# A fused attention and feed-forward kernel: half of the tokens prepared later, and a new order of instructions on every engine

## The diff under test

Before the loop only token tiles 0 to 3 are normalised, transposed and split. Tiles 4 to 7 are transposed between the first projections, into the banks `ps_pv` and `ps_o` (the list `ps_x`), and the instructions that read their tokens wait for them. The statistics of the second half stay ahead of the loop; its scales are computed after the low parts of tiles 0 to 3. The waits for the bias rows move to the first GELU and the first sums of the feed-forward output. The order of every engine's loop is another one. The number of slots gets a name, SLOTS, and stays 2. No arithmetic is added or removed. In the helpers `% 2` becomes `% SLOTS`. The diff, cut; of the orders mostly the new lines are shown:

```diff
@@ names @@
+SLOTS = 2
...
@@ banks @@
+        ps_x = ps_s + [ps_pv, ps_o, ps_pv, ps_o]
...
@@ swap @@
-                after(sp, rope_done, n - 1)
-                sp.dma_start(rope_sin[0:64, n % 2, :], part[64:128, n % 2, :]).then_inc(swap_landed[n % 2], 16)
-                sp.dma_start(rope_sin[64:128, n % 2, :], part[0:64, n % 2, :]).then_inc(swap_landed[n % 2], 16)
+                after(sp, rope_done, n - SLOTS + 1)
...
@@ SyncE, order @@
             for turn in range(15):
+                store(turn - 7, 5)
+                load_w2(turn - 1, 1)
+                load_w2(turn - 1, 2)
+                load_x_again(turn - 1, 0)
                 load_w1(turn - 1, 0)
+                load_w2(turn - 1, 3)
+                transpose_prob(turn - 1, 0, 0)
+                transpose_prob(turn - 1, 0, 1)
+                swap(turn - 1, "K1")
+                if turn > 0:
+                    load_codes(turn, 3)
+                    load_codes(turn, 4)
+                swap(turn - 1, "Q4")
+                if turn > 0:
+                    load_codes(turn, 5)
+                swap(turn - 1, "Q5")
                 if turn > 0:
                     load_codes(turn, 6)
                     load_codes(turn, 7)
...
@@ SyncE, order @@
+                swap(turn - 1, "Q7")
+                if turn > 0:
+                    load_codes(turn, 8)
+                load_w1(turn - 1, 1)
+                transpose_prob(turn - 1, 2, 0)
+                if turn > 0:
+                    load_codes(turn, 9)
                 if turn + 1 > 0:
+                    load_codes(turn + 1, 0)
                     load_codes(turn + 1, 1)
                 transpose_prob(turn - 1, 2, 1)
+                store(turn - 7, 7)
                 swap(turn, "K0")
+                load_w1(turn - 1, 2)
+                store(turn - 6, 0)
+                swap(turn, "Q0")
+                swap(turn, "Q1")
+                transpose_prob(turn - 1, 3, 0)
+                store(turn - 6, 1)
+                load_w1(turn - 1, 3)
+                store(turn - 6, 2)
+                swap(turn, "Q2")
+                load_w2(turn, 0)
+                load_x_again(turn - 1, 1)
                 if turn + 1 > 0:
                     load_codes(turn + 1, 2)
+                transpose_prob(turn - 1, 3, 1)
+                store(turn - 6, 3)
+                store(turn - 6, 4)
+                swap(turn, "Q3")
...
@@ GpSimd @@
+                nc.gpsimd.tensor_tensor(lo, rot[:, n % SLOTS, :], hi, ALU.subtract).then_inc(rope_lo, 1)
+
+
+            def normalise_tokens(g, t):
+                if g:
+                    return
                 pool.wait_ge(ln_step, SHIFT_STEP[t // 4])
                 nc.gpsimd.tensor_scalar(acc[:, t, :], yacc[:, t, :], rstd[:, t:t + 1], shift[:, t:t + 1],
                                         ALU.mult, ALU.add).then_inc(ln_done, 1)
 
+            for t in range(TT // 2):
+                normalise_tokens(0, t)
             scale_v(0)
             split_lo_v(0)
             pool.wait_ge(table_landed, 16)
 
+            for turn in range(10):
+                normalise_tokens(turn - 1, 5)
+                rot_lo(turn - 2, "Q3")
+                scale_b(turn - 2, 1)
+                scale_b(turn - 2, 2)
+                if turn - 1 > 0:
+                    scale_v(turn - 1)
+                scale_b(turn - 2, 3)
+                split_lo_b(turn - 2, 0)
+                split_lo_b(turn - 2, 1)
+                split_lo_b(turn - 2, 2)
+                split_lo_b(turn - 2, 3)
+                rope_cos(turn - 2, "K1")
+                normalise_tokens(turn - 1, 6)
+                rope_cos(turn - 2, "Q4")
+                rope_sum(turn - 2, "K1")
+                rot_lo(turn - 2, "K1")
+                rope_cos(turn - 2, "Q5")
+                normalise_tokens(turn - 1, 7)
+                rope_sum(turn - 2, "Q4")
+                rot_lo(turn - 2, "Q4")
+                rope_cos(turn - 2, "Q6")
+                rope_sum(turn - 2, "Q5")
+                rope_sum(turn - 2, "Q6")
+                rot_lo(turn - 2, "Q5")
+                rot_lo(turn - 2, "Q6")
+                rope_cos(turn - 2, "Q7")
+                rope_sum(turn - 2, "Q7")
+                rot_lo(turn - 2, "Q7")
+                rope_cos(turn - 1, "K0")
+                if turn - 1 > 0:
+                    split_lo_v(turn - 1)
+                rope_cos(turn - 1, "Q0")
+                rope_sum(turn - 1, "K0")
+                rot_lo(turn - 1, "K0")
+                rope_sum(turn - 1, "Q0")
+                rope_cos(turn - 1, "Q1")
+                rot_lo(turn - 1, "Q0")
+                normalise_tokens(turn, 4)
+                scale_b(turn - 1, 0)
+                rope_sum(turn - 1, "Q1")
+                rot_lo(turn - 1, "Q1")
+                rope_cos(turn - 1, "Q2")
+                rope_cos(turn - 1, "Q3")
+                rope_sum(turn - 1, "Q2")
+                rope_sum(turn - 1, "Q3")
+                rot_lo(turn - 1, "Q2")
...
@@ ScalarE, gelu @@
+                if n == 0:
+                    act.wait_ge(bias_landed, 32)
...
@@ ScalarE @@
-            def xT_hi(t):
+            def xT_hi(g, t):
+                if g:
+                    return
                 act.wait_ge(xT_done, t + 1)
                 nc.scalar.activation(xnT_hi[:, :, P * t:P * t + P],
-                                     ps_s[t % 4][:, :].rearrange("p (k n) -> p k n", n=P), ACT.Copy, scale=X_SCALE
+                                     ps_x[t][:, :].rearrange("p (k n) -> p k n", n=P), ACT.Copy, scale=X_SCALE
                                      ).then_inc(xT_hi_done, 1)
...
@@ ScalarE, order @@
-            xT_hi(0)
-            xT_hi(1)
+            xT_hi(0, 0)
+            xT_hi(0, 1)
             read_v(0)
             sqrt(1)
-            xT_hi(2)
-            xT_hi(3)
+            xT_hi(0, 2)
+            xT_hi(0, 3)
             split_hi_v(0)
-            for t in range(4, TT):
-                xT_hi(t)
             act.wait_ge(qk_scale_landed, 32)
-            act.wait_ge(bias_landed, 32)
 
             for turn in range(10):
+                first_partial(turn - 1, "Q3")
+                rot_hi(turn - 1, "Q1")
+                xT_hi(turn - 1, 7)
...
@@ ScalarE, order @@
                 first_partial(turn, "K0")
+                h_split_hi(turn - 1, 1, 0)
+                read_q(turn, 0)
+                read_q(turn, 1)
                 aT_split_hi(turn - 1, 2, 0)
                 split_hi_w1(turn - 1, 0)
+                h_split_hi(turn - 1, 1, 1)
+                exps(turn - 1, 3, 0)
+                aT_split_hi(turn - 1, 2, 1)
+                exps(turn - 1, 3, 1)
                 read_q(turn, 2)
                 first_partial(turn, "Q0")
                 read_q(turn, 3)
+                read_b(turn, 0)
+                prob_hi(turn - 1, 3, 0)
                 exps(turn - 1, 3, 2)
                 exps(turn - 1, 3, 3)
                 split_hi_w1(turn - 1, 1)
+                xT_hi(turn, 4)
+                first_partial(turn, "Q1")
+                tanh(turn - 1, 3)
+                xT_hi(turn, 5)
                 prob_hi(turn - 1, 3, 1)
                 if turn + 1 > 0:
                     read_v(turn + 1)
+                tanh(turn - 1, 4)
+                rot_hi(turn, "K0")
+                tanh(turn - 1, 5)
+                read_b(turn, 1)
+                read_b(turn, 2)
+                prob_hi(turn - 1, 3, 2)
+                first_partial(turn, "Q2")
+                xT_hi(turn, 6)
+                rot_hi(turn, "Q0")
+                split_hi_w1(turn - 1, 2)
+                read_b(turn, 3)
...
@@ VectorE @@
-            def layernorm(half):
-                tiles = range(4 * half, 4 * half + 4)
+            def token_stats(half):
+                n = LN_STEPS * half
+                for t in range(4 * half, 4 * half + 4):
+                    if t % 2 == 0:
+                        dve.wait_ge(x_landed[t // 2], 16)
+                    nc.vector.bn_stats(stats[:, t, :], yacc[:, t, :]).then_inc(ln_step, 1)
+                for t in range(4 * half, 4 * half + 4):
+                    dve.wait_ge(ln_step, n + t % 4 + 1)
+                    nc.vector.bn_aggr(meanvar[:, t, :], stats[:, t, :]).then_inc(ln_step, 1)
+                dve.wait_ge(ln_step, n + 8)
+                cols = slice(4 * half, 4 * half + 4)
+                nc.vector.tensor_scalar(var_eps[:, cols], meanvar[:, cols, 1], EPS, None, ALU.add
+                                        ).then_inc(ln_step, 1)
+
+            def token_scales(half):
                 cols = slice(4 * half, 4 * half + 4)
                 n = LN_STEPS * half
                 ve, r0, r1 = var_eps[:, cols], newton[:, 0, cols], newton[:, 1, cols]
-                for t in tiles:
-                    if t % 2 == 0:
-                        dve.wait_ge(x_landed[t // 2], 16)
-                    nc.vector.bn_stats(stats[:, t, :], yacc[:, t, :]).then_inc(ln_step, 1)
-                for t in tiles:
```

(197 more changed lines are left out.)

451 lines of the change are left out of this document (124 added, 327 removed).

## The program it belongs to

```python
def attention(xn):            # b=4, s=256, hidden 512; 32 heads, 8 kv heads, head 128
    q, k, v = xn @ dequant(q), xn @ dequant(k), xn @ dequant(v)   # (codes - 8) * scale of 128 rows
    q, k = rope(q), rope(k)
    scores = q k^T * 128**-0.5 + causal mask
    return (softmax(scores) @ v) @ dequant(o)
def ffn(xn):                  # 512 -> 2048 -> 512
    return gelu(xn @ inter_w + inter_b) @ output_w + output_b
xn = layernorm(x)
return x + attention(xn) * silu(ffn(xn))
```

## The kernel as it stood

| | before |
|---|---|
| time, median of 3 | 739.11 us (736.83 to 740.79) |
| profiled execution | 738.62 us, span 736.8 us |
| granted TensorE clock, mean | 0.984 |
| TensorE busy | 674.1 us (91%) |
| VectorE busy | 615.3 us (84%) |
| ScalarE busy | 505.7 us (69%) |
| GpSimd busy | 412.1 us (56%) |

### Profiler output for the unedited kernel

One profiled execution on the slowest core, in us unless ns is written; L12 is line 12 of the kernel. 1 busy time (PEld: TensorE's weight loads), 2 busy tenths in 40 slices (PEclk: granted clock), 3 DMA queues, 4 the chain that ended last, 5 costly groups with the idle time before them and its releaser, 6 DMA issues.

```text
span 736.8 us, 14580 instructions
## 1 busy us (share of the span) xinstructions
PE 674.1 (91%) x4512; PEld 387.3 (53%) x4512; DVE 615.3 (84%) x1518; ACT 505.7 (69%) x1308; POOL 412.1 (56%) x332
## 2 busy tenths in 40 slices
PE   2588899998999989999999999999899999999895
PEld 2155464745556464754647464654546556574542
DVE  6678878797898969888798978779698998879787
ACT  3549586785958768486867859476786868578381
POOL 3674737567373855637474774638476483737500
PEclk9869999999999999999999999999999999999999
DMA  9763636625575436535385375745456442345515
GB/s 324 225 198 86 149 54 176 146 65 129 108 215 122 109 87 163 146 82 149 59 224 141 83 130 122 166 97 118 83 169 161 101 101 58 65 79 143 94 36 158
DMA packets 139276, 94.38 MB, mean 128 GB/s; under 512 B 105920, under 2 KB 106176, under 8 KB 139200
## 3 DMA queue, kind: packets, MB, share of 16 engines
q1 hardware_dynamic: 139056, 93.38, 51.9%
q10 hardware_dynamic: 144, 0.07, 0.0%
HBM read 45.18 MB, written 2.10 MB: 64 GB/s over the span
## 4 chain that ended last, share of the span: by engine, by line
PE 54%; DVE 22%; issue 7%; DMA 7%; SPq 4%; POOL 4%; ACT 2%; POOLq 0%; DVEq 0%; ACTq 0%
DVE part L854 8%; PE ps_proj L1148 6%; PE ps_proj L1149 5%; PE ps_o L1241 5%; DMA rope_sin<-part 5%; PE ps_o L1243 5%; PE ps_o L1242 5%; PE ps_proj L1129 4%; PE ps_proj L1130 4%; PE ps_proj L1131 4%; DVE rope_sin L862 3%; DVE prob L901 3%; PE ps_o L1192 2%; DVE acc L924 2%; PE ps_o L1193 2%
## 5 line engine op out<-in xcount | busy, mean ns | idle before, releaser
L854 DVE SCALAR_TENSOR_TENSOR part<-ps_proj,q_scale,part 128x512 f32<-128x512 f32 x192 | 143.3, 746 | 20.9 <-PE ps_proj L1149 15.4
L429 POOL TENSOR_TENSOR rot<-part,const 128x512 f32<-128x512 f32 x80 | 110.1, 1380 | 87.9 <-DVE part L854 87.9
L437 POOL TENSOR_TENSOR rot<-rot,rope_sin 128x512 f32<-128x512 f32 x80 | 104.4, 1305 | 73.1 <-DVE rope_sin L862 73.1
L1241 PE MATMUL ps_o<-wb_hi,aT_hi 128*128 128x512 f16 x256 | 97.4, 380 | 14.0 <-DVE yacc L961 6.7
L901 DVE SCALAR_TENSOR_TENSOR prob<-ps_s,rowinv,prob 128x128 f16<-128x128 f32 (+1 forms) x256 | 90.2, 410 | 22.4 <-ACT prob L632 22.4
L1148 PE MATMUL ps_proj<-xnT_hi,wq_code 128*128 128x512 f16 x256 | 100.1, 391 | 7.3 <-DVE part L854 6.3
L1149 PE MATMUL ps_proj<-xnT_lo,wq_code 128*128 128x512 f16 x256 | 99.9, 390 | 0.0
L1243 PE MATMUL ps_o<-wb_hi,aT_lo 128*128 128x512 f16 x256 | 97.1, 379 | 0.0
L1242 PE MATMUL ps_o<-wb_lo,aT_hi 128*128 128x512 f16 x256 | 97.1, 379 | 0.0
L419 POOL TENSOR_TENSOR wb_lo<-b_stage,wb_hi 128x512 f16<-128x512 f32 x32 | 40.5, 1276 | 92.4 <-ACT wb_hi L560 92.4
L862 DVE TENSOR_TENSOR rope_sin<-rope_sin,const 128x512 f32<-128x512 f32 x80 | 72.6, 908 | 20.1 <-DMA rope_sin<-part 19.9
(11 more groups left out here) (104 smaller groups left out, 1815.8 us busy)
## 6 DMA issues: line engine op xcount, KB each, us to landing
code_ring<-codes SPq DMA_DIRECT2D x80, 256.0 KB, 3.6
rope_sin<-part SPq DMA_DIRECT2D x160, 128.0 KB, 2.3
scale_buf<-scales SPq DMA_DIRECT2D x40, 256.0 KB, 4.4
w_stage<-w SPq DMA_DIRECT2D x32, 256.0 KB, 3.8
yacc<-x SPq DMA_DIRECT2D x4, 512.0 KB, 5.4
pT<-prob SPq DMA_TRANSPOSE x64, 3.7
scale_buf<-x SPq DMA_DIRECT2D x1, 1024.0 KB, 5.3
b_stage<-x SPq DMA_DIRECT2D x1, 1024.0 KB, 6.9
```

The lines of the kernel that those rows point to most:

```text
L429: nc.gpsimd.tensor_tensor(rot[:, n % 2, :], part[:, n % 2, :], cos_t, ALU.mult).then_inc(cos_done, 1)
L437: nc.gpsimd.tensor_tensor(rot[:, n % 2, :], rot[:, n % 2, :], rope_sin[:, n % 2, :], ALU.add).then_inc(rope_done, 1)
L854: nc.vector.scalar_tensor_tensor(out=part[:, n % 2, :], in0=ps_proj[k % 2][:, :], scalar=scale, in1=part[:, n % 2, :], op0=ALU.mult, op1=A ...
L1241: nc.tensor.matmul(ps_o[:, :], aT_hi[:, b % 2, h, q], wb_hi[:, h, :], start=h == 0, stop=False)
```

## Timing with the edit

Change in run time: -0.67%.

The changed kernel took 734.20 us (median of 20; 731.14 to 737.79) against 738.99 us before: a ratio of 0.9933, 95% interval 0.9919 to 0.9947, so 0.7% faster. The forecast was 731 us. The profiled execution took 735.95 us with a span of 734.1 us.

What follows compares the result with a forecast made beforehand. TensorE was taken to bound the steady part, and a DMA chain to the bias row the start. From 739 us, minus 6 at the start, minus 2 in the steady part and 0 in the tail gave 731 us, range 720 to 744.

Steps and rivals of the forecast that it cites:

- minus 6 at the start, and it reaches the end: Start of the kernel: first K0 partial at about 18.5 us, 6 us earlier, a gain kept to the end.
- The charge of 1 us for the moved preparation: Start: four low-part copies, 2.7 us of VectorE, moved among the K0 to Q3 partials, would cost 1 us.
- The steady term, "minus 2": Steady groups: more work between feed-forward product and next output projection cuts TensorE's largest wait, 6.7 us in all; 2 us gained.
- the tail is left at 0: End of the kernel: no gain or loss was counted, 0 us.
- The way to the other side: Steady groups: TensorE waits about 1.5 us more in each of eight, 12 back against 6 gained, 745 us; slower 0.16.

## Review

### Why the forecast came out near, and where its reasons failed

The forecast was 731 us, 8 us under 739: 6 from the start, 2 from the steady groups, none from the tail. Measured were 734.2 us, a ratio of 0.9933 (0.9919 to 0.9947), so 4.9 us. The direction and the range held. The main step, that the start makes the gain, did not. The runs split the 4.9 us otherwise: 8 to 9 us from the new orders, less 3 to 5 us that one load costs in the tail, and from the new start nothing that stands out of the noise. That the forecast came out near is luck.

**The main cause is the new orders of the loops.** With the new orders and the old start (all tokens prepared ahead of the loops, the bias rows waited for there) the kernel took 734.81 us, a ratio of 0.9947 (0.9925 to 0.9969), so 3.9 us of the 4.9 that 0.9933 stands for. With the new start in the old orders the ratio was 0.9994 (0.9970 to 1.0017), an interval that leaves at most 2.2 us to the start. And with the tail's loss taken away by moving one load, the new orders gave 0.9888 (0.9845 to 0.9931) with the new start and 0.9884 (0.9848 to 0.9920) with the old one.

**The step that failed: "minus 6 at the start, and it reaches the end".** The forecast took the wait for the bias row and half of the tokens' preparation out of the path to the first projection, charged 1 us for the preparation that is moved behind it, and let the rest arrive at the end. The mechanism at the very start was there and larger than forecast: ScalarE's first partial sum of K0 went from 24.61 to 16.53 us, where 18.5 was forecast. But the forecast priced the first instruction of a chain and took the rest as a fixed follow-up. Three things stand in the way of the head start:

- ScalarE runs its list in order. Behind K0's partial stands the split of the first feed-forward weights, and their load lands at 23.2 us; the engine was idle for 4.97 us there (row below). The preparation of tokens 4 to 7, which had lain in the old wait for the bias, could have filled that idle time; it was moved behind it. No run put it there.
- With that split moved, Q0's partial came 4 us earlier (20.28 us), Q1's only 0.9 us, since ScalarE then waited 2.96 us for K0's sine product: in the code Q1's sum goes into the slot of `part` that K0 had, and waits for the products that read it. The time did not fall (734.54 us).
- The tokens' other half is work that must be done before K1: the four copies of low parts on VectorE lie between 31.0 and 46.7 us after the change. With the old start in the same orders K1's first partial sum came at 61.48 us, with the new one at 61.78.

ScalarE's timeline after the change, from 16 us on (start us, us; the idle time in brackets):

```profile
17.11 1.14 ACT L537 ACTIVATE wq_code<-code_ring 128x512 f16<-128x512 int32 x2
23.22 0.63 ACT L576 ACTIVATE w_hi<-w_stage 128x512 f16<-128x512 f32 x1 [4.97 <-DMA w_stage<-w]
```

The Trainium skill, "Perfetto Trace Analysis", section "Tensor Engine Instruction (MATMUL, LD_WEIGHTS)", says that ScalarE, VectorE and GpSimd take their instructions strictly first in, first out. The trace agrees: the Q0 partial, whose TensorE input was complete at about 21.1 us, started at 24.27, right behind the two instructions ahead of it.

The charge of 1 us for the moved preparation was too small; it measured about 3. Waiting for the bias first with tokens 4 to 7 still moved gave 736.92 us and a ratio of 0.9991 (0.9964 to 1.0019), K1 at 64.37 us. Against the old start in the same orders (0.9947, K1 at 61.48 us) that prices the moved preparation at 3.3 us, 2.9 us at K1; against the changed kernel (0.9933, K1 at 61.78 us) it prices the moved bias wait at 4.3 us, 2.6 us at K1. So the two halves of the new start nearly cancel, and the old arrangement, which prepares during the wait, is as good as the new one within the noise.

Nor did an earlier K1 come out at the end. With the new start alone K1 came 4.4 us earlier, with only the code loads of the first round moved (old orders otherwise) 1.9 us earlier, and neither ratio is clear of 1 (0.9994 and 0.9996).

**The steady term, "minus 2": the wait that it names is gone, but what it was worth isn't shown.** The forecast took 2 us off because more work would lie between the feed-forward product and the next output projection. TensorE's 6.7 us wait of the output projection for the feed-forward sum (140 to 680 us) is gone, but 3.9 and 3.0 us of waits of the projections for their banks, read later by VectorE and ScalarE, took part of its place (1.7 for VectorE from 140 to 680 us before, by the same view, in the row below), and 4.6 us put down to no engine (0.9 before). All listed waits of that stretch add up to 19.2 us before and 18.9 after.

```profile
PE ps_proj L1148 <- DVE part L854: 1.7, 5, 0.4
```

The six groups from K0's first partial sum in the second group to that in the last one took 510.9 to 512.2 us in the four traces with the old orders (mean 511.5) and 508.0 to 511.4 in the seven with the new ones (mean 510.0). That is 1.5 us, the size of the forecast's 2, with ranges that overlap. Taken from K1 in the first group the same stretch is 3.1 us shorter (552.7 against 549.5), but 1.6 of it fall between that K1 and the next K0 (41.1 against 39.5 us), still in the start.

The rest of the orders' gain lies in the first group and in the end. Between the trace of the kernel before and the mean of the three traces of the new orders with the load of the tail moved are 7.3 us of span: 3.3 up to K1 (65.2 against 61.9), 1.8 from there to K0 of the last group, and 2.2 from there on (120.1 against 117.9). The ratios of two of these kernels, 0.9888 and 0.9884, make 8.3 to 8.6 us of 739. That this is near the forecast's 8 is chance: the forecast had three quarters of its 8 from the preparation and the bias wait.

**The term "the tail is left at 0" left out a load that costs 3 to 5 us.** In the new order of SyncE a reload of 1 MB of x stands between the last two transposes of the probabilities. It is issued at 710.97 us, the transpose at 712.81, and that transpose takes 7.46 us where its neighbours take 3.6; TensorE waits 5.1 us for it. With the reload issued 29 us earlier the slowest of the last four transposes took 3.7 us, and the kernel took 730.01 us instead of 734.20; by the ratios that is 3.3 us with the new start (0.9933 to 0.9888) and 4.7 with the old one (0.9947 to 0.9884). Part of it is TensorE's clock: behind the 5.1 us of idle time its matmuls of 512 columns started 0.43 us apart up to about 723.9 us and 0.22 us apart from there on, so about 1.6 us (half of that stretch) go to the lower level (1.2 GHz). With the reload moved the same matmuls were 0.22 us apart from the first on. SyncE's rows after the change (start us, us):

```profile
689.96 20.96 SPq L303 DMA_TRANSPOSE pT<-prob  x3
710.97 0.90 SPq L315 DMA_DIRECT2D b_stage<-x  x1
712.81 2.41 SPq L303 DMA_TRANSPOSE pT<-prob  x1
```

The diff showed this line, and the page before had the time: 6.9 us for this reload, which now stands right ahead of the last transpose of the chain. The Trainium skill, "DMA: Bandwidth & Descriptors", section "Issuing engines are not separate DMA queues", says that transfers run on the same 16 DMA engines and interleave whoever issued them; the trace agrees, as the transpose took 7.46 us, twice the undisturbed time, and the load 6.5 us, where it took 5.2 to 5.5 in the three kernels that issue it earlier.

**The way to the other side did not come.** The forecast feared 1.5 us more of waiting in each group, since a rotary product stands behind the next tile's sums with two slots. The six groups of the steady part got 1.5 us shorter on average, not 9 longer.

**What stays open.** Which lines of the new orders win, in the first group and behind it, isn't settled. Clearing the output weights' work and the code loads out of the old kernel's first round gave 735.49 us (ratio 0.9967, 0.9937 to 0.9997), but putting that work back into the first round of the new orders cost nothing measurable (0.9895 against 0.9884), and moving the code loads alone gave 0.9996. The clock is a rival there: over the first 66 us TensorE's granted clock was 0.84 before and 0.90 to 0.97 in the seven traces of the new orders, and no run took it apart from the order. How the gain divides among the engines' orders, in the later groups and in the end, no run isolates.

### What to carry to other kernels

A wait that is taken off the head of a chain is worth at most the distance to the next late arrival in the same engine's list: look for the next load that this list waits for, and price a milestone where both versions have done the same work (here K1), not the first instruction. Even that is an upper bound: K1 came 4.4 us earlier with the new start alone, and the time did not move beyond its noise. When a long wait goes, add up the waits that are left before you call it a gain. Work that fills a wait is free only while the wait is there; do not move both. In a reordered queue, read the tail alone: a large transfer that may go anywhere should not stand right ahead of the small one that ends the chain.

### What the runs showed of the hardware

The DMA transposes of the tail (from 680 us on) landed in 3.6 to 3.7 us in the median of each trace of the new orders, and the last one in 7.3 to 7.9 us in the four kernels that issued the 1 MB reload just ahead of it. In the kernel before, one transpose of the tail took 7.3 us as well, the one issued at 677.64 us, 1.2 us after the same reload; TensorE's idle time up to that transpose's landing was 2.9 us, where it was 5.1 us in the changed kernel and 0.8 us with the reload moved. In both traces with the longer wait the matmuls behind it ran at the lower level of the clock for some 3 us.

TensorE's granted clock differed in the first group between arrangements of the same work. From 40 to 50 us it was 0.50 before, the lower of the two levels (1.2 GHz), and 1.00 (2.4 GHz) with the old start in the new orders, where TensorE was busy for about as long, with more and smaller matmuls (before, then old start and new orders):

```profile
40.00:50.00 10.00, 7.69 (x36) 3.82 (x37) 5.96 (x13) 4.44 (x9) 6.16 (x6) 0.50 0.64 179
```

```profile
40.00:50.00 10.00, 7.89 (x113) 6.67 (x113) 9.11 (x17) 5.50 (x13) 9.26 (x7) 1.00 0.46 145
```

In the first of them the value product's matmuls started 0.11 us apart from 48.1 to 50.5 us and 0.06 us apart from there on, so the lower level cost about 1.2 us (half of that stretch) there. Projections that started at 37.10 us, right behind an idle piece of 1.66 us, already ran at it (0.61 us each, where those of 34.84 us took 0.39). No run took the clock apart from the order.
